# Two layers of a convolutional network: three squared operands moved into PSUM, a gate, a reciprocal and some sums issued earlier

**Profiler page.** How to read it: one execution, slowest core, us unless ns; L and a number is a source line. 1 busy time by engine, 2 the same in 40 slices (tenths; PEclk the granted TensorE clock), 3 DMA queues, 4 the chain that set the end, 5 groups by cost and what they waited for, 6 DMA issues and landing times. The chain is left out here.

```text
span 1289.8 us, 12691 instructions; the slowest of 8 cores (1261.8 to 1289.8 us)
## 1 busy us (share of the span) xinstructions
PE 971.0 (75%) x4210; PEld 647.2 (50%) x4210; DVE 923.0 (72%) x1221; ACT 789.9 (61%) x931; POOL 726.5 (56%) x540
## 2 busy tenths in 40 slices
PE   4764045887898888788788896276988889897995
PEld 3542034665665656566566564132433333336995
DVE  2778917999898999999999889154566556563433
ACT  1858654776868768877886765123556455565552
POOL 0256755787675777687678574023244343433865
PEclk9966577998888999999998888678899889998998
DMA  6688890336354543725354440499677566616999
GB/s 199 230 302 302 297 271 1 123 114 169 100 145 123 142 127 123 195 92 152 123 154 120 118 106 33 100 193 167 142 153 170 121 147 141 140 39 135 288 303 319
DMA packets 72240, 206.90 MB, mean 160 GB/s; under 512 B 6598, under 2 KB 42592, under 8 KB 60640
## 3 DMA queue, kind: packets, MB, share of 16 engines
q1 hardware_dynamic: 71196, 205.65, 58.7%
q10 hardware_dynamic: 980, 0.45, 0.2%
HBM read 132.89 MB, written 73.19 MB: 160 GB/s over the span
## 5 line engine op out<-in xcount | busy, mean ns | idle before, releaser
L1109 PE MATMUL pC<-xg,tp 112*128 112x512 f32 x512 | 261.3, 661 | 30.9 <-issue 28.3
L1238 DVE TENSOR_TENSOR hs<-pC,zt 64x256 f32<-64x256 f32 x256 | 106.8, 417 | 118.0 <-ACT zt L1152 112.4
L1109 PEld LDWEIGHTS pC<-xg,tp 112*128 112x128 f32 x512 | 100.2, 203 | 162.3 <-issue 149.0
L938 POOL TENSOR_TENSOR fa<-fi,stage 128x1024 f32<-128x1024 f32 x32 | 75.5, 2360 | 180.6 <-ACT fi L755 164.7
L1292 POOL TENSOR_SCALAR xg<-xg,rstd,nmr 112x1088 f32<-112x1088 f32 x64 | 79.0, 1248 | 139.6 <-DVE nmr L1185 139.6
L767 ACT ACTIVATE ot<-pZ 128x1024 f32<-128x1024 f32 x32 | 66.8, 2089 | 142.1 <-PE pZ L674 111.9
L1152 ACT ACTIVATE zt<-pC 64x512 f32<-64x512 f32 x128 | 74.3, 592 | 125.4 <-PE pC L1109 101.8
L693 PE MATMUL pZ<-av,kept 128*128 128x512 f32 x128 | 79.3, 705 | 78.2 <-ACT fi L755 69.0
L659 PE MATMUL pZ<-first,xnT 128*128 128x256 f32 x512 | 135.3, 388 | 0.0
L659 PEld LDWEIGHTS pZ<-first,xnT 128*128 128x128 f32 x512 | 100.0, 195 | 22.5 <-issue 1.1
L1448 POOL TENSOR_TENSOR x1t<-x1t,b_o 128x512 f32<-128x512 f32 x64 | 80.3, 1291 | 49.9 <-DMA x1t<-x1n 49.9
(11 more groups left out here) (161 smaller groups left out, 2405.4 us busy)
## 6 DMA issues: line engine op xcount, KB each, us to landing
xg<-x SPq DMA_DIRECT2D x32, 544.0 KB, 7.3
stage<-in_x SPq DMA_DIRECT2D x8, 2048.0 KB, 10.6
stage<-in_x SPq DMA_DIRECT2D x16, 1024.0 KB, 6.5
stage<-btabs SPq DMA_DIRECT2D x64, 256.0 KB, 7.1
x1t<-x1n SPq DMA_DIRECT2D x32, 512.0 KB, 10.4
out_y<-x1t SPq DMA_DIRECT2D x32, 512.0 KB, 10.9
x<-ot SPq DMA_DIRECT2D x56, 272.0 KB
tp<-in_taps SPq DMA_DIRECT2D x32, 448.0 KB, 4.9
```

The lines of the kernel that those rows point to most:

```text
L938: g.tensor_tensor(w2c(fa[par][:, :]), f, pair(tables[:, 0, :]), ALU.mult).then_inc(p_done, 1)
L1109: last = pe.matmul(pC[c % NPS][:, :], tp[g % NTP][:, cc, dist, :], src, start=dist == 0, stop=dist == 1)
L1238: tts(hs[b * HR:(b + 1) * HR, c, :], pC[c % NPS][0:HR, cols], zt[c % 2][:, cols], ALU.mult).then_inc(bt_done, 1)
```

**Old kernel.**

| what | value |
|---|---|
| time, median of 3 runs | 1307.27 us (1292.35 to 1312.42) |
| profiled execution | 1291.64 us; span of its slowest core 1289.8 us |
| layer 1, 250 to 350 us | VectorE busy 94.32, TensorE 84.36, ScalarE 76.30, GpSimd 73.65 us; clock 0.93 |
| layer 1, 650 to 750 us | VectorE busy 92.13, TensorE 84.36, ScalarE 71.91, GpSimd 72.78 us; clock 0.90 |
| layer 2, 850 to 950 us | TensorE busy 79.09, VectorE 54.75, ScalarE 44.97, GpSimd 30.52 us; clock 0.86 |
| layer 2, 950 to 1050 us | TensorE busy 83.13, VectorE 58.92, ScalarE 54.00, GpSimd 45.05 us; clock 0.93 |
| nT of two units in a row starts (VectorE, line 870) | 413.41 and 431.58 us |
| reciprocal of two batches in a row starts (VectorE, line 1182) | 936.69 and 955.60 us |
| TensorE between two batches | work on one ends at 938.03 us, on the next begins at 939.78 us |

**Reference program.**

```python
# layer 0 of the reference (called layer 1 below)
xn = group_norm(x, 32 groups)                       # x: 16 x 128 x 128 x 128
fg = sigmoid(xn @ Wf + bf + 2);  ig = sigmoid(xn @ Wi + bi)
delta = softplus(xn @ Wd + bd) * 0.1
A, Bf = scaled FFTs of the 7x7 kernels (complex)
inp = delta * ig * (Bf * xn)                        # complex product, halves of channels
h = 0;  16 times:  h = fg * (A * h) + inp           # fg scales real and imaginary part
x = x + h
# layer 1 of the reference (called layer 2 below)
xn = group_norm(x, 32 groups)
a = ifft(fft(A_kernel)) * sigmoid(circular_conv(xn, gate_A))   # non-zero on a 7x7 corner
b = circular_conv(xn, B_kernel) * sigmoid(circular_conv(xn, gate_B))
h = 8 steps of h = c * h + v from a and b, in closed form (softplus)
x = x + h @ W_out + b_out
```

**Patch.** In layer 1 the tiles nT and T2 leave SBUF: VectorE writes them into the two banks of pD, which held delta, once the product with delta has been formed, and reads them there, as ScalarE's squares do. TensorE writes the next delta after e4, the last reader of T2, instead of after the product. The second half of the next unit's gates is evicted between the first two squares and the two of d, instead of after them. GpSimd's product p waits for the d before it. In layer 2 VectorE computes reciprocal and shift (`inverse`) after the first of a batch's four counts (each two instructions) instead of after the fourth, and GpSimd sums the next batch's statistics before its corner row instead of after it.

```diff
-        NAMES = "p nt0 nt1 d0 d1 nT D E T2 e4 c1M c2M c1N c2N pN1 pN2 alpha beta".split()
+        NAMES = "p nt0 nt1 d0 d1 D E e4 c1M c2M c1N c2N pN1 pN2 alpha beta".split()
...
                 if u + 1 < UNITS:
-                    pe.wait_ge(g_done, u + 1)
+                    pe.wait_ge(v_done, vn(u, "e4"))
                     delta(u + 1)
...
                 square("st", pZ[:, 1, :], nt, scale=-1.0, bias=s["half"][:, :])
+                if u + 1 < UNITS:
+                    gate(u + 1, 1)
                 act.wait_ge(p_done, pn(u, "d"))
                 square("D", t("D"), d)
...
-                square("TT", pZ[:, 0, :], t("nT"))
+                square("TT", pZ[:, 0, :], pD[:, 0, :])
-                square("sT", pZ[:, 1, :], t("nT"), scale=-1.0, bias=s["half"][:, :])
+                square("sT", pZ[:, 1, :], pD[:, 0, :], scale=-1.0, bias=s["half"][:, :])
-                square("sq", pZ[:, 0, :], t("T2"), bias=s["half"][:, :])
+                square("sq", pZ[:, 0, :], pD[:, 1, :], bias=s["half"][:, :])
...
             first_squares(0)
-            gate(1, 1)
...
                     first_squares(u + 1)
-                if u + 2 < UNITS:
-                    gate(u + 2, 1)
...
+                v.wait_ge(g_done, u + 1)
-                step("nT", lambda: tsc(t("nT"), d, 2.0, K0, ALU.mult, ALU.subtract))
+                step("nT", lambda: tsc(pD[:, 0, :], d, 2.0, K0, ALU.mult, ALU.subtract))
...
                 v.wait_ge(bx_done, u + 1)
-                v.wait_ge(g_done, u + 1)
...
-                step("T2", lambda: tsc(t("T2"), t("D"), -2.0, K0, ALU.mult, ALU.add))
+                step("T2", lambda: tsc(pD[:, 1, :], t("D"), -2.0, K0, ALU.mult, ALU.add))
...
-                step("c1N", lambda: tsc(t("c1N"), t("nT"), -1.0, t("D"), ALU.add, ALU.mult))
+                step("c1N", lambda: tsc(t("c1N"), pD[:, 0, :], -1.0, t("D"), ALU.add, ALU.mult))
...
-                step("e4", lambda: tsc(K1, t("T2"), 1.0, t("E"), ALU.add, ALU.mult))
+                step("e4", lambda: tsc(K1, pD[:, 1, :], 1.0, t("E"), ALU.add, ALU.mult))
...
+                after(g, p_done, pn(u - 1, "d"))
                 g.tensor_tensor(half(t("p")), fr, fim, ALU.mult).then_inc(p_done, 1)
...
-                for g, b in early.get(q, ()):
+                group = early.get(q, ())
+                for g, b in group[:1]:
                     count(g, b)
                 if q in root_at:
                     inverse(root_at[q])
+                for g, b in group[1:]:
+                    count(g, b)
...
+            sums(0)
             for n in range(NB):
-                sums(n)
                 squares(n)
                 normalise(n)
+                if n + 1 < NB:
+                    sums(n + 1)
                 if G_CORNER <= n < G_CORNER + TAPS:
                     corner_row(n - G_CORNER)
```

**Effect.** Run time went down by 5.8%.

The kernel became faster: 1225.24 us (median of 4 runs, 1223.78 to 1234.41) against 1307.79 us (median of 4, 1292.35 to 1312.42). The ratio is 0.942, with a 95% interval of 0.932 to 0.952. The forecast was 1262 us (1240 to 1287), so the way was right and the forecast gain was too small: 45 us forecast, 82.6 us measured. In some executions, whatever the kernel, the cores of one die show a lower granted clock and the time is some per cent longer; the ratios, and the totals of the experiments where more than one run remains, leave these out (of the last kernel, for one, three runs of 1229.6 to 1242.13 us). Compared so, the kernel before took 1298.1 us beside the first four experiments, and the change is worth 72.9 us.

What follows compares the result with a forecast made beforehand. VectorE was taken to set layer 1's pace, except where x1 stores hold it up, and TensorE layer 2's. The sum was 1307.3 - 25 (layer 1) - 22 (layer 2) = 1260 us; the prediction was 1262 us, range 1240 to 1287.

Steps and rivals of the forecast that it cites:

- layer 2's term: Layer 2, TensorE's waits: 23 us from the earlier reciprocal plus 12 us from earlier sums, 35 us, of which 22 kept.
- the waits behind the corner rows: Layer 2: GpSimd's sums ahead of the corner rows take away about 1.5 to 2 us in seven batches, 12 us.
- 25 us from 1.07 us of VectorE's time in three units of four: Layer 1: c1N and e4 fall to 0.68 us each; units waiting for the x1 store, one in four, won't shrink.
- the earlier gate as a loop: Layer 1's second loop, from gates' second half to first squares, loses two squares (1.28 us), so it doesn't take over.
- The strongest way to the other side: Both layers: three effects cancel the gain and it ends no faster, at 1309 us; within 2% 0.13, slower 0.03.
- VectorE's contention moving to another step: Layer 1, part of the case for no gain: VectorE's contention only moves to other steps; no size of its own.
- Delta starting after e4: Layer 1, part of the case for no gain: it lengthens the loop into softplus; no size of its own.
- The clock taking back layer 2's gaps: Layer 2, part of the case for no gain: the throttle takes back the gaps removed; no size of its own.

Runs made afterwards that it cites:

- the last kernel: The whole change with c1M moved two steps up, ahead of nT: 1199.7 us, ratio 0.932 to the kernel before.
- the first four experiments: Kernel before with both layer-2 edits (1247.39 us), reciprocal and shift alone (1232.29 to 1268.6), filled waits (1301.23 to 1315.84); whole change with gate's second half put back (1243.09).

**Why the forecast had the direction right and the size wrong.**

**The main cause of the outcome is layer 2: its waits went, and with them the low clock.** With layer 2's two edits alone the kernel took 1247.4 us against 1298.1 us for the kernel before, timed beside it: 50.8 of the 72.9 us that the whole change (1225.2 us) brings by the same measure. The stretch from the third to the last batch shows it: 274 us on the average of the cores before, 223 with both edits, 228 when only the reciprocal and shift were moved ahead of the last three counts. Before, VectorE computed them behind eight statistics of 0.67 us, so GpSimd normalised late and TensorE stood idle 1.75 us ahead of nearly every pair of groups, and 1.9 us more for the sums behind four of the seven corner rows. These waits were in the engine's own queue, between convolutions that otherwise fill it. Now most batches take 15.3 us instead of 17.8 to 22.4 us.

**The failed step: layer 2's term, in which the clock had the wrong sign.** The forecast summed layer 2's waits to 35 us. That sum was right: TensorE's idle time between the third and the last batch fell by 36.5 us. Its parts were less so: the waits behind the corner rows, put at 12 us, fell by 7.5 us, and one early wait of 8.8 us, which was not in the sum, made up for it. The forecast then kept 22 us, as the first batches wait for DMA, which took nothing off the 36.5 us, and because "TensorE's granted clock is only 0.86 to 0.93 there and a denser TensorE may be granted less". The opposite happened: the clock rose from 0.92 to 0.98 over those batches and to 1.00 (2.4 GHz) in most of them, and the same work took 16.4 us less. Together that is 52.9 us where the forecast had 22; with 52.9 its own sum would have given 1229 us. With products that nobody reads put on TensorE into the waits, and no wait removed, the clock was 1.00 in the corner batches instead of 0.92, and each took 19.3 us instead of 20.9. So the low clock was a price of the waits, 1.6 us on top of 3.7 us of idle time in such a batch. It was not paid every time: one batch with the same two waits (973.43 to 992.74 us) ran at 1.00, and what spared it is open. The Trainium skill, in TensorE: Matmul & The Clock Gate, section "Part 1: The HAM clock gate (the "warmup" mystery)", puts it as "the default state is throttled, and activity releases the throttle"; the filled waits agree. That the clock was costing time could be read before the change: on the same instructions TensorE was busy 15.64 us in a batch at clock 1.00 (955.60 to 973.43 us) and 17.24 us in one at 0.92 (992.74 to 1013.65 us); only what lowered it was guessed.

**Layer 1: the size was nearly right, by luck.** The forecast said 25 us from 1.07 us of VectorE's time in three units of four. The totals leave 22.2 us for it. VectorE's steps c1N and e4, which read nT and T2, did fall, from 1.27 and 1.16 to 0.68 us. But VectorE's busy time in layer 1 hardly moved, 534.1 to 532.9 us, because c1M, the very step whose 0.68 us the forecast took as its measure, rose from 0.68 to 1.78 us on the average: the gates come earlier, GpSimd's product fa starts just ahead of c1M in every other unit, and c1M, which reads two SBUF tiles, ends 0.56 us after fa does. Once TensorE has idled 2.6 us for the late steps it runs at half speed for a time, so such a unit takes 20.3 us and the one behind it 17.3. With c1M ahead of nT, VectorE's busy time was 499.5 us, layer 1 was 29 us shorter in the profiled execution, and the kernel took 1199.7 us. What the change did bring in layer 1 is evenness: before, units ran at 17.9 us in some stretches and at 20.4 us in others, so the stage took 590 to 625 us depending on the core and the execution, and the slowest core sets the kernel's time; now it takes 589 to 591 us on every core. The Trainium skill, SBUF — State Buffer, in the section "SBUF: two separate sides", calls the pair of ports that GpSimd and VectorE share an exclusive lock, for a VectorE operation with two SBUF inputs as well, against a GpSimd operation that reads SBUF; the timelines agree, as c1M, begun 0.08 us behind fa's 2.35 us, takes 2.83 us and ends 0.56 us after fa.

**What the two parts of layer 1 do is not additive.** nT and T2 in PSUM, with layer 2 changed and the gate where it was, gave 1243.1 us, 4.3 us below layer 2's edits alone, although VectorE had 30 us less to do: TensorE waited 2.8 us for the gates in many units, ran the sums at half speed, and such a unit took 20.4 us whatever VectorE did. The gate's place alone gave 1241.4 us, 6.0 us below. Both differences lie within the spread of the runs, and the stage says the same: on the average of the cores layer 1 took 605 us with neither, 605 with PSUM, 602 with the gate and 590 with both. Both together gave 22.2 us. GpSimd's p waiting for the d before it was in all of these kernels and was not tried by itself. The forecast treated the earlier gate as a loop that merely "doesn't take over"; its worth was that it ends the wait behind which the clock fell (TensorE waited 60.6 us for the gates between 250 and 750 us before, 70.4 us with PSUM alone, 9.7 with the gate's place alone and 13.7 with both).

**The strongest way to the other side** named three things. VectorE's contention moving to another step came true: it moved to c1M and held part of the gain back; with c1M moved ahead the kernel took 25.5 us less and layer 1 33 us less. Delta starting after e4 cost TensorE 11.3 us of waiting between 250 and 750 us, up to 0.9 us each. The clock taking back layer 2's gaps did not happen; it rose.

**What to carry to other kernels.**

When the engine with the full queue idles for one or two microseconds again and again, read the granted clock of the same windows: the wait costs its length and, on TensorE, what the lower clock adds behind it (here 36.5 us and 16.4 us). Where the kernel's time is that of the slowest core, compare a stage on every core: a total can hide that one stage runs in two rhythms. A small instruction that releases another engine, such as a reciprocal, belongs ahead of bulk work that nobody waits for. Before an engine's start is moved, look at what its neighbour on the shared SBUF ports will be doing then, and keep operations with two SBUF inputs out of that moment or give one input a place in PSUM.

**What the runs showed of the hardware that was not expected.**

- Dense f32 products ran at a granted clock of 1.00 while all eight cores were at work (with the change, 950 to 1050 us: TensorE busy 100 of 100 us at 1.00 on each of the eight), and in the kernel before products that nobody reads raised the clock of corner batches from mostly 0.92 to 1.00.
- A start 0.08 us later than a GpSimd operation on two SBUF tiles turned a VectorE step of 0.68 us into 2.83 us; begun 0.34 us ahead of it the step took 0.68 us.
- Layer 1 has two rhythms with the same code: 17.9 us a unit at clock 1.00 and 20.4 us at 0.83, before the change. Behind the first unit 10 of 30 took 20 us or more in the profiled execution, and 22 of 30 in that of the kernel with only the reciprocal moved, whose layer 1 is the same. In the profiled execution the slow stretches (from 311 and from 693 us) each began right behind a unit of 19.8 to 20.1 us at clock 1.00; what turns one rhythm into the other was not tried.
